# Phases 3 and 4 of a four-phase transformer kernel in one block, and its opening rearranged

### What is the reference?

```python
# x: (64, 64, 128), ctx: (64, 64, 64), itok: (64, 64, 64) names in 0..7
x = x + xattn(layernorm(x), ctx, Wq, Wk, Wv, Wo, bo)     # 16 heads of 64, softmax over 64 keys
x = x + moe(layernorm(x), ...)                           # shared expert + top 4 of 8, SwiGLU, hidden 341
x = x + ensemble(layernorm(x), ctx, itok, proj_in, proj_out)
x = x + bitffn(layernorm(x), w_gate, w_up, w_down)

def ensemble(x, weights, names, proj_in, proj_out):      # 8 members, hidden 256
    h = relu(einsum('edi,bsi->bsed', proj_in, x))
    o = einsum('eid,bsed->bsei', proj_out, h)
    gate = einsum('bks,bkse->bse', weights, one_hot(names, 8))
    return einsum('bsei,bse->bsi', o, gate)

def act_quant(x):                                        # per token
    scale = 127 / clip(max(abs(x), -1), 1e-5)
    return clip(round(x * scale), -128, 127) / scale
def bitlinear(x, w):                                     # w ternary, scaled by mean(abs(w))
    return act_quant(x) @ weight_quant(w).T
def bitffn(x, w_gate, w_up, w_down):                     # hidden 512
    return bitlinear(silu(bitlinear(x, w_gate)) * bitlinear(x, w_up), w_down)
```

### What was edited?

The folding block now normalises chunk 0 on GpSimd beside the folding of G, loads the context for chunk 0, and loads the rest of X last; the other seven chunks' statistics become a stage "first stats" in chunk 0 of phase 1. The product of Wv and Wo moves behind the queries of chunk 0. In chunk 0 the casts to QB are shared by ScalarE (two), VectorE (two) and GpSimd (four). The weights wv, wo and wvT lie in a lent part of `nat`. Phase 4 loses its own block: `Dense` holds its stages, chunk 0's quantised rows are transposed at step 14 of the last chunk of phase 3 ("q_turned"), and its products follow the last product of phase 3 on TensorE, ahead of the last chunk's "back", "add", "stats" and "scales". Its `body` is that of before; pr and qr lie in pin_n and pout_n.

```diff
@@ -273,57 +291,60 @@
                     @block.sync
                     def _(sp):
                         sp.dma_start(wq[:, :, :], Wq.rearrange("i (h c) -> i h c", h=HP)).then_inc(s_wq, 16)
-                        sp.dma_start(wk[:, :, :], Wk.rearrange("i (h c) -> i h c", h=HP)).then_inc(s_w, 16)
-                        for q in range(4):
-                            n = TILES // 4
-                            sp.dma_start(X[:, q * n:(q + 1) * n, :], x_t[:, q * n:(q + 1) * n, :]).then_inc(s_x[q // 2], 16)
+                        sp.dma_start(X[:, 0:CT, :], x_t[:, 0:CT, :]).then_inc(s_x[0], 16)
+                        sp.dma_start(wv, Wv.rearrange("i (h c) -> i h c", h=HP)).then_inc(s_wv, 16)
+                        sp.wait_ge(s_empty, 3)
+                        load_t(sp, 0)
+                        sp.dma_start(wo, Wo.rearrange("(h p) n -> p h n", p=P)).then_inc(s_wo, 16)
+                        sp.dma_start(bo_bc[:, :], bo.rearrange("(a n) -> a n", a=1).to_broadcast([P, D])).then_inc(s_ones, 16)
+                        for j in range(CT):
+                            load_v(sp, 0, j)
+                        for a, b in ((CT, 2 * CT), (2 * CT, 4 * CT), (4 * CT, 6 * CT), (6 * CT, TILES)):
+                            sp.dma_start(X[:, a:b, :], x_t[:, a:b, :]).then_inc(s_x[1], 16)
...
+                        pool.memset(wkT[:, :, :, :], 0.0).then_inc(s_const, 1)
+                        pool.memset(st_t[:, :, :], 0.0).then_inc(s_empty, 1)
+                        me.done(pool.memset(st_v[:, :, :, :, :], 0.0))
+                        me.wait()
+                        for par in range(2):
+                            pool.memset(st_v[par * S:(par + 1) * S, :, :, par, DC:DC + 1], 1.0).then_inc(s_empty, 1)
+                        pool.wait_ge(s_empty, 3)
+                        pool.memset(wvT, 0.0).then_inc(s_const, 1)
+                        me.done(pool.memset(sel[:, :, :, :], 0.0))
+                        pool.wait_ge(s_stats, 1)
+                        normalise(pool, s_norm, dev, xn, 0, s_xn)
+                        me.wait()
                         for base in (0, -HEADS):
                             me.done(pool.affine_select(out=sel[:, :, :, :], in_=sel[:, :, :, :],
...
+                        dve.wait_ge(s_x[0], 16)
+                        statistics(dve, me, bs, ag, 0)
+                        me.wait()
+                        dve.sem_inc(s_stats, 1)
...
                         do("scoresT", j, t, 2 * j, c, r - 1)
+                        if first:
+                            do("first stats", 2 + j, 0, 0, 0)
...
                     do("project", 0, o, 12, c, r + turned[3] + 1)
+                    if first:
+                        do("first stats", 6, 0, 0, 0)
                     if more:
                         do("max", 0, a, 12, c + 1)
                     do("project", 1, o, 12, c, r + turned[3] + 1)
                     if more:
                         do("maxT", 0, a, 14, c + 1)
                     do("project", 2, o, 12, c)
+                    if first:
+                        do("first stats", 7, 0, 0, 0)
                     if more:
                         do("max", 1, a, 15, c + 1)
                     else:
@@ -492,9 +500,12 @@
                     do("ctxT", 0, 0, 2, 0)
...
                         do("query", h, 0, TQ.index(h) if h in TQ else 4 + RQ.index(h), 0, 1)
+                    do("fold", 0, 0, 0, 0)
                     do("max", 0, 0, 0, 0)
                     do("maxT", 0, 0, 2, 0)
+                    do("fold low", 0, 0, 0, 0)
                     do("max", 1, 0, 3, 0)
+                    do("first stats", 1, 0, 0, 0)
 
...
+                            elif stage == "fold":
+                                pe.wait_ge(s_wo, 16)
+                                for h in range(HP):
+                                    if h % 4 == 0:
+                                        O.wait_free(pe, h // 4)
+                                    ins = pe.matmul(O.bank(h // 4)[:, h % 4 * P:h % 4 * P + P],
+                                                    wvT[:, h, :, :].rearrange("p a c -> p (a c)"), wo[:, h, :], start=True, stop=True)
+                                    if h % 4 == 3:
+                                        ins.then_inc(O.full, 1)
...
+                                if isinstance(c, int) and c == 0 and Q_ORDER.index(j) in QB_ACT:
+                                    if j in TQ:
+                                        act.wait_ge(T.mid, TQ.index(j) + 1)
+                                    else:
+                                        R.wait_mid(act, n)
+                                    act.copy(QB[:, j, :], raw(QH[:, j, :])).then_inc(s_qba, 1)
+                            elif stage == "fold":
+                                for i in range(2):
+                                    O.wait_full(act, i)
+                                    act.copy(VH[:, 4 * i:4 * i + 4, :].rearrange("p h c -> p (h c)"), O.bank(i)[:, :]).then_inc(O.mid, 1)
...
+                                if isinstance(c, int) and c == 0 and Q_ORDER.index(j) in QB_DVE:
+                                    dve.tensor_copy(QB[:, j, :], raw(QH[:, j, :])).then_inc(s_qbv, 1)
+                            elif stage == "fold low":
+                                for i in range(2):
+                                    O.wait_mid(dve, i)
+                                    dve.tensor_tensor(VL[:, 4 * i:4 * i + 4, :].rearrange("p h c -> p (h c)"), O.bank(i)[:, :],
+                                                      raw(VH[:, 4 * i:4 * i + 4, :]).rearrange("p h c -> p (h c)"), ALU.subtract).then_inc(O.free, 1)
+                            elif stage == "first stats":
+                                if j == 1:
+                                    dve.wait_ge(s_x[1], 64)
+                                statistics(dve, me, bs, ag, j)
+                                me.wait()
+                                dve.sem_inc(s_stats, 1)
...
-            QUANT = {4: "q_norm", 11: "q_largest", 12: "q_rounded"}
+            QUANT = {4: "q_norm", 11: "q_largest", 12: "q_rounded", 14: "q_turned"}
...
-                for v in sorted(FINISH):
-                    do(FINISH[v], r_item(CHUNKS, 0) - 1, CHUNKS - 1, 1)
+                body = dense.run(do4, do, r_item(CHUNKS, 0), clear4)
+                with eng.Fori(2, CHUNKS - 2) as c:
+                    body(c, True, True, True, True, True, do4)
+                    clear4()
+                body(CHUNKS - 2, True, True, True, True, False, do4)
+                body(CHUNKS - 1, True, True, True, False, False, do4)
+                body(CHUNKS, False, True, True, False, False, do4)
+                do4("add", 0, CHUNKS - 1)
...
+                        elif stage == "q_turned":
+                            pe.wait_ge(quant.s_xr, 1)
+                            R.wait_free(pe, 2 * CHUNKS - 1)
+                            for j in range(CT):
+                                ins = pe.transpose(R.bank(0)[:, j * P:(j + 1) * P], quant.xr[:, j, :], ident[:, :])
+                            ins.then_inc(R.full, 1)
...
+                        elif stage == "q_turned":
+                            R.wait_full(act, 2 * CHUNKS - 1)
+                            act.activation(dense.xqT[:, :, :].rearrange("p t d -> p (t d)"), R.bank(0)[:, :], ACT.Copy,
+                                           bias=-ROUND).then_inc(dense.XT.free, 1)
+                            act.wait_ge(dense.XT.free, 2)
+                            act.sem_inc(R.free, 1)
...
+                        elif stage == "q_turned":
+                            quant.scales(dve)
+                            dve.wait_ge(quant.s_dgu, 1)
...
+            def run(self, do, do3, item, clear):
+
+                for j in range(CT):
+                    do("up", j, 0)
+                do3("back", item, CHUNKS - 1, 1)
+                do("norm", 0, 1)
+                do3("add", item, CHUNKS - 1, 1)
+                do("largest", 0, 0)
+                do("quant", 0, 1)
+                do("rounded", 0, 1)
+                do("xT", 0, 1)
+                do("scales", 0, 1)
+                do("requant", 0, 0)
+                do("norm", 0, 2)
+                do3("stats", item, CHUNKS - 1, 1)
+                do3("scales", item, CHUNKS - 1, 1)
+                self.body(1, True, True, False, True, True, do)
+                clear()
+                return self.body
```

More of the change, by code:

```diff
@@ L257, in kernel_program, with load_t, load_v @@
             bs, ag = sb(p1, "bs", [P, CT, 6]), sb(p1, "ag", [P, CT, 2])
+            xn, dev = sb(p1, "xn1", [P, CT, D]), sb(p1, "dev1", [P, CT, 1])
+            s_xn, s_norm, s_stats, s_stt = (sem(p1, n) for n in ("s1_xn", "s1_norm", "s1_stats", "s1_st_t"))
+            s_stv = [sem(p1, f"s1_st_v{j}") for j in range(CT)]
+            s_x, s_wo, s_ones = [sem(p1, "s1_x_first"), sem(p1, "s1_x_rest")], sem(p1, "s1_wo"), sem(p1, "s1_bo_there")
```

(202 more changed lines are left out.)

257 lines of the change are left out of this document (39 added, 218 removed).

### Where does the old version spend its time?

One profiled execution on the slowest core, in us unless ns is written; L12 is line 12 of the kernel. 1 busy time (PEld: TensorE's weight loads), 2 busy tenths in 40 slices (PEclk: granted clock), 3 DMA queues, 4 the chain that ended last, 5 costly groups with the idle time before them and its releaser, 6 DMA issues. The chain is left out here.

```text
span 1121.9 us, 20700 instructions
## 1 busy us (share of the span) xinstructions
PE 1025.9 (91%) x6281; PEld 808.8 (72%) x6287; DVE 836.5 (75%) x1751; ACT 578.6 (52%) x1079; POOL 599.2 (53%) x530
## 2 busy tenths in 40 slices
PE   3799999999998799999999999999979999997665
PEld 3577777777777587878778787878858888885333
DVE  4566776776767557767776767677779999998897
ACT  2343343343343456556565556565545555554686
POOL 3541540550440146565656565655639999997442
PEclk8899999999999999999999999999989999999699
DMA  5550000000000223122222222223100000000001
GB/s 144 136 147 8 15 16 7 14 16 7 14 7 1 67 72 108 57 96 66 86 74 85 73 83 69 89 62 103 49 1 1 1 0 0 0 0 1 11 28 38
DMA packets 72422, 51.89 MB, mean 46 GB/s; under 512 B 38404, under 2 KB 57094, under 8 KB 72374
## 3 DMA queue, kind: packets, MB, share of 16 engines
q1 hardware_dynamic: 71110, 50.45, 15.7%
q10 hardware_dynamic: 1264, 0.85, 0.3%
HBM read 49.04 MB, written 2.24 MB: 46 GB/s over the span
## 5 line engine op out<-in xcount | busy, mean ns | idle before, releaser
L1091 POOL TENSOR_TENSOR act<-act,WB 128x512 f32<-128x512 f32 (+1 forms) x176 | 227.4, 1294 | 183.2 <-ACT act L1053 183.1
L1124 DVE TENSOR_TENSOR HL<-bank,HH 128x512 fp32r<-128x512 f32 x192 | 132.6, 691 | 105.3 <-ACT HH L1058 102.0
L1058 ACT CAST HH<-bank 128x512 fp32r<-128x512 f32 x192 | 112.7, 587 | 110.1 <-DVE bank L1120 102.6
L762 POOL TENSOR_TENSOR QB<-QH,one 128x512 bf16<-128x512 f32 x64 | 65.0, 1043 | 183.3 <-ACT QH L709 183.2
L1053 ACT ACTIVATE act<-bank 128x512 f32<-128x512 f32 x192 | 115.4, 601 | 63.5 <-PE bank L994 57.9
L1120 DVE TENSOR_TENSOR bank<-bank,act 128x512 f32<-128x512 f32 x192 | 132.8, 691 | 10.8 <-POOL act L1091 7.6
L1492 ACT ACTIVATE HH<-bank 128x512 fp32r<-128x512 f32 x128 | 76.8, 600 | 79.4 <-PE bank L1445 78.4
L1276 POOL TENSOR_TENSOR masked<-same,chl 128x512 fp32r<-128x512 f32 x64 | 84.3, 1318 | 17.0 <-DVE same L1267 17.0
L1546 DVE SCALAR_TENSOR_TENSOR HL<-bank,HH 128x512 fp32r<-128x512 f32 x128 | 83.4, 679 | 2.2 <-ACT HH L1492 2.1
L632 PE MATMUL bank<-st_v,PT 128*64 128x130 f32 x1024 | 74.0, 281 | 8.8 <-DVE On L825 6.8
L1525 POOL TENSOR_TENSOR acc<-acc,part 128x512 f32<-128x512 f32 x56 | 78.8, 1407 | 6.0 <-DVE part L1554 5.7
(11 more groups left out here) (251 smaller groups left out, 2595.0 us busy)
## 6 DMA issues: line engine op xcount, KB each, us to landing
WB<-wmem SPq DMA_DIRECT2D x64, 256.0 KB, 3.2
WB<-wmem SPq DMA_DIRECT2D x32, 170.0 KB
X<-in_x SPq DMA_DIRECT2D x4, 512.0 KB, 9.7
st_t<-in_ctx SPq DMA_DIRECT2D x16, 128.0 KB, 2.7
st_v<-in_ctx SPq DMA_DIRECT2D x64, 32.0 KB, 2.2
nat<-in_L_ffn_W SPq DMA_DIRECT2D x4, 512.0 KB
nat<-in_itok_BxS2xS SPq DMA_DIRECT2D x16, 128.0 KB, 3.5
nat<-in_ctx SPq DMA_DIRECT2D x16, 128.0 KB, 6.3
```

What stands on the lines that cost most here:

```text
L1058: act.copy(HH[0:m, v % HD, :], U2.bank(v)[0:m, :]).then_inc(s_hi, 1)
L1091: pool.tensor_tensor(act1[0:m, v % HD, :], act1[0:m, v % HD, :], WB[0:m, s % SLOTS, :], ALU.mult).then_inc(s_gated, 1)
L1124: dve.tensor_tensor(HL[0:m, v % HD, :], U2.bank(v)[0:m, :], raw(HH[0:m, v % HD, :]), ALU.subtract).then_inc(U2.free, 1)
```

### How long did it take before?

| | |
|---|---|
| median of 3 runs | 1124.56 us (1124.26 to 1127.13) |
| profiled execution | 1123.63 us, span 1121.9 us |
| busy: PE, DVE, ACT, POOL | 91%, 75%, 52%, 53% |
| 20 to 25 us: PE, DVE busy | 0.00, 4.29 us |
| 50 to 55 us: PE, DVE busy | 4.59, 3.59 us |
| 1035 to 1040 us: PE, DVE busy; granted clock | 1.09, 2.31 us; 0.56 |
| 1070 to 1080 us: PE, DVE busy | 6.51, 9.69 us |
| statistics before, 16 tiles: BATCH_NORM_STATS2, AGGREGATE | 3.19, 1.17 us (twice) |
| V fold, 16 matmuls | 2.88 us |
| casts to QB, GpSimd, chunk 0 | 8.04 us for 8 |
| GpSimd: normalisation of chunk 0 | 25.04 to 28.20 us |

### What did the forecast say?

The prediction placed the change at the start, where the first chunk waits, and the joint of phases 3 and 4, with phase 4 then at VectorE's pace: 1124.6 - 5.3 - 4.5 = 1114.8 us, range 1108 to 1120.

### Faster or slower?

The kernel now needs 1.4% less time.

The changed kernel takes 1110.12 us (median of 4 runs, 1109.14 to 1111.17) against 1125.28 us before (median of 4, 1124.26 to 1127.13): a ratio of 0.9864, 95% interval 0.9847 to 0.9881, or 15 us less. Its profiled execution took 1109.14 us, with a span of 1107.4 us.

The account below looks back on a forecast made before the run.

Parts of the forecast that it names:

- The first block's end: Opening: Sync queue probably ends the folding block at 18 to 21 us, so the first transposition comes 8.3 us earlier.
- Casts against V fold: Opening: splitting the QB casts relieves GpSimd's 8.04 us chain, but V fold (2.88 us) and extra casts replace it; counted zero.
- Statistics in chunk 0: Phase 1, chunk 0: seven rounds, about 1.7 us each on VectorE, partly in its idle time; charged 3 us.
- strongest rival: Opening: Sync queue holds the first block until 24 us, all statistics (12 us) delay TensorE; about 1132 us; slower given 0.03.
- The joint: Phases 3 to 4: chunk 1's products begin 5.2 us sooner, less 0.7 us for a transpose inside phase 3; gain 4.5 us.
- The transposition now inside it: Phase 3: a transpose moved into it from phase 4 was to cost 0.7 us.

### Why was the prediction right in direction and range, and short in size?

**Main cause.** The change takes 15 us off because two places where TensorE stood idle behind a chain of small work were rearranged. Each was also measured alone: with only the new opening the kernel took 9.7 us less by its ratio (interval 6.4 to 12.9), with only the new joint of phases 3 and 4 it took 6.1 us less (4.5 to 7.8). The prediction added up 9.8 us. What it was short by lies in the opening: 3.5 us at the first block's end and 2.3 us up to the first scores.

In the opening, the first transposition of chunk 0 moved from 28.26 to 16.47 us. The first block ended 8.5 us sooner (24.4 to 15.9 us), and 3.3 us came from the normalisation, which now runs before the block's end instead of behind it. Before, VectorE spent 9.0 us of that block (12.84 to 21.87) on the statistics of all 32 tiles and 1.3 us on V's low part; now only chunk 0's round is left there. A third piece was in no term of the prediction. TensorE had waited for the loads of all three weights before it transposed Wk; now it waits for Wk alone:

```profile
10.24 1.11 PE L339 MATMUL bank<-ident,wk 64*128 64x64 f32 x8 [3.46 <-DMA wo<-in_L_xattn_Wo]
```

```profile
6.77 1.11 PE L359 MATMUL bank<-ident,wk 64*128 64x64 f32 x8
```

The first line is of the kernel before, the second of the kernel after. The products for G began 2.5 us sooner for it (12.95 and 10.40 us). How the 8.5 us divide among the three was not measured. With the statistics of chunks 1 to 7 put back into the folding block, behind the late load of X, the transposition came at 35.55 us and the kernel took 1125.12 us: this shows what seven rounds cost ahead of the block's end (12.8 us, and 6.3 us of waiting for X), not what the old opening lost by them.

At the joint, it is the order: with one block but chunk 7 finished ahead of chunk 0's products, the stretch from the last weighing to the first product of chunk 1 was 17.67 us, against 13.10 us in the change and 18.64 us before.

**The first block's end: mis-sized.** The prediction let the Sync queue hold the block until 18 to 21 us, from 9.05 us for four X loads before. The transposition came at 16.47 us where about 20 was forecast, and the term measured 11.8 us for 8.3. The rest of that forecast fits: the queue went on at 4.98 us (5 forecast), and the eight context loads took 5.15 us (5.17). The error was to take the 9.05 us as a cost of the loads. The four issues before took 0.58, 0.79, 5.27 and 2.28 us, begun at 1.90 us behind the weights, and the DMA engines' busy share from 4 to 10 us was 1.07 to 1.19 (the view's share can pass 1). After, four loads of 0.25 to 0.5 MB took 0.51 to 1.19 us each, 3.00 us in all, and the share from 12 to 15 us was 0.17 to 0.57. The long issue thus went with a full queue, so it can't be carried to an empty one. That the fullness causes it is argued, since nothing was run that only changes what is queued ahead. That the queue ended the block at all held by 0.2 us: ScalarE's last copy ended at 15.65 us, the last issue at 15.87.

**Casts against V fold: counted zero.** The prediction let the shared casts and the moved V fold cancel. The first scores were 2.3 us further ahead than the transposition in the profiled execution. But the stretch between the two took 15.45, 15.76, 17.33 and 17.35 us in four kernels with the same opening, and 17.73 us before; with all casts on GpSimd 16.72 us. So zero to 2.3 us, not settled.

**Statistics in chunk 0: 3 us charged.** With them left out the kernel took 1105.43 us, 4.5 us less by the ratios; they are 12.8 us of work, of which most hides in VectorE's idle time. The cost has two parts. One is a wait: in two traces in which the granted clock of chunk 0 was 1.00, it took 46.50 us with them and 44.05 without, 2.45 us more. TensorE stands behind VectorE:

```profile
38.99 0.66 PE L649 MATMUL bank<-st_v,PT 128*64 128x130 f32 x8 [2.77 <-DVE On L870]
```

The other is the clock. After the change TensorE was busy 2.23 us of 35 to 40 us, and from 40 to 45 us it was granted 0.66; chunk 0 then took 47.90 us. The fall came in some executions and not in others: with the same opening and the old joint the clock stayed at 1.00. The 2.44 us by which chunk 0 became longer between the two profiled executions is thus a balance, as the kernel before lost clock there too (0.61 from 46 to 50 us). The prediction's strongest rival let all the statistics, 12 us, land in TensorE's path: that is refuted. Its time of about 1132 us was also added up wrongly. A block held until 24 us still ends 4.3 us sooner by the prediction's own count, so that 12 us lost against 4.3 and 4.5 us gained give about 1128 us.

**The joint: 4.5 us forecast.** The shape was as forecast: the first product at 1024.56 us, 1.0 us after the last weighing, while GpSimd added until 1025.9, and 5.54 us shorter up to chunk 1 (5.2 forecast). Another 0.7 us is gained in the later chunks of phase 4: chunk 2's first product to chunk 3's takes 9.11 us after and 9.82 before. Phase 3 pays for it with 1.8 us. The transposition now inside it cost 0.57 us (from chunk 6's residual to the last weighing 15.50 us before, 16.07 after; 0.7 forecast). The other 1.2 us was in no term of the prediction: 0.5 us up to the first residual of phase 3, and 0.1 us in each chunk after it, in every one-block kernel (25.06 against 24.95 us for one of them), by no row that names a cause. That stays open. From the last residual of phase 2 to the end the change took 297.47 us against 301.92, 4.45 us less. So the 4.5 us forecast was hit with errors that cancel, partly by luck, and the 6.1 us of the joint measured alone agree with it within their interval.

**What leaked and was not in the sum.** In phase 1 behind chunk 0 the lead fell by 1.6 us. 1.2 us of it is the last chunk of phase 1: 36.06 us before and 37.26 after, the granted clock 0.95 and 0.91, VectorE and ScalarE busy just as long. The windows of the two kernels for this chunk, before first:

```profile
339.36:375.42 36.06, 31.42 (x300) 25.27 (x300) 21.93 (x67) 10.31 (x23) 0.00 (x0) 0.95 0.01 2
```

```profile
328.14:365.40 37.26, 32.63 (x300) 26.16 (x300) 21.93 (x67) 10.31 (x23) 0.00 (x0) 0.91 0.01 2
```

This goes with the statistics in chunk 0: the four traces that have them there show 0.91 and 36.8 to 37.3 us in this last chunk, the four without 0.95 and 35.9 to 36.1 us. How they reach so far is not shown.

The Trainium skill, "TensorE: Matmul & The Clock Gate", section "What's actually happening", says that the clock has two levels, that the lower is the default and that activity releases it; the trace agrees: from 22 to 32 us, with TensorE idle until 28.26, the kernel before was granted 0.50, the level of 1.2 GHz, and the kernel after, busy 7.78 of the same 10 us, had 1.00. At the start of chunk 0 this is little: from the first transposition to the second product of the queries 3.85 us passed before and 3.65 after.

### What carries over to other kernels?

Look at the engine that ends a block last and ask of each of its instructions, and of each load that it waits for, who needs it next. Here work for later chunks went into the first chunk's idle time at a fifth to a third of its length (12.8 us of statistics for 2.4 to 4.5 us), while ahead of the block's end it counted whole. At a joint of phases, merging the blocks gave 1.0 us at the seam and, with the transposition moved into it, made phase 3 1.8 us longer; what paid was to put the next phase's independent products into the wait for the last sum (4.6 us). And don't carry the duration of a DMA issue from a crowded queue to an empty one.

### What did the runs show of the hardware?

An issue on the Sync queue took up to 5.27 us with 1.5 MB of weights and the earlier parts of X ahead of it, and 0.51 to 1.19 us in the kernel after, where the DMA engines' busy share was 0.17 to 0.57 from 12 to 15 us. The Trainium skill, "DMA: Bandwidth & Descriptors", section "Issuing engines are not separate DMA queues", calls the time that a sequencer takes to initiate a DMA usually small relative to the DMA itself; the issues after agree (0.51 to 1.19 us, 3.1 to 6.9 us to landing), the one of 5.27 us before doesn't (7.6 to 11.3 us to landing for the four of its kind), and there the measurement decides.

The opening and chunk 0 are the same code in three kernels (the change, its opening alone, the finish first), and yet chunk 0's residual came at 79.82, 79.19 and 83.62 us. The matmuls show a part of it. The timeline of the one-block kernel with the finish first, TensorE:

```profile
20.93 0.63 PE L584 MATMUL bank<-XH,GL 128*128 128x512 f32 x1
...
21.36 0.63 PE L584 MATMUL bank<-XL,GH 128*128 128x512 f32 x1
...
21.78 0.63 PE L584 MATMUL bank<-XH,GH 128*128 128x512 f32 x1
...
23.05 0.39 PE L584 MATMUL bank<-XH,GH 128*128 128x512 f32 x1
...
23.28 0.40 PE L584 MATMUL bank<-XH,GL 128*128 128x512 f32 x1
```

They start 0.43 us apart up to 22.64 us and 0.23 us apart from 23.05 us, although the windows of 2 us give a granted clock of 1.00 throughout. In the kernel after, the closer spacing began with the second matmul, at 20.12 us. Where the record does show a low clock, the spacing changes alike: the kernel before starts its products of 256 columns 0.21 us apart from 46 to 48.5 us, in a stretch granted 0.61, and 0.12 us apart from 53.7 us, in one granted 1.00. So the wide spacing is most likely the level of 1.2 GHz, which the record missed. And a single trace of such an opening is good to some 4 us only.
